# Keys and values two sequences ahead, one piece of one-hots on ScalarE, bias rows as three bfloat16 parts

## The diff under test

There are three parts. (1) Keys and values are projected, split and shifted two sequences ahead of their use, in four buffers, with two semaphores for the shifting transfers; ScalarE makes the middle part that GpSimd made. (2) Piece 0 of each sequence's one-hots is made by ScalarE, in two halves of 1,024 columns, as Square(place - partition) and then Relu(1 - that). (3) Four of the bias products use three bfloat16 parts of the bias in three rows and a bfloat16 matrix of three rows of ones; the parts are made once by GpSimd in the first stage.

```diff
+        for b in range(GB):
+            prepare(0, b)
+        own = core.const["part_rows"]
+        nc.gpsimd.tensor_copy(part[0], core.bias_all).then_inc(split, 1)
...
+        nc.gpsimd.tensor_tensor(core.all_parts, part[0], part[2], ALU.add).then_inc(core.parts_set, 1)
+        with p.Fori(1, G) as g:
...
-                    ins = nc.tensor.matmul(out, core.ones_row, core.bias["ffn0"], start=False, stop=True)
+                    ins = nc.tensor.matmul(out, core.three_rows, core.bias_parts["ffn0"], start=False, stop=True)
...
-    kvs = [arena.take(3 * GT, BF16) for _ in range(2)]
+    kvs = [arena.take(3 * GT, BF16) for _ in range(GB)]
...
         def split_kv(g, b):
-            p.wait_ge(kvd.sem, kvd.at(g, b + 1))
             k4 = parts(b)
-            nc.gpsimd.tensor_tensor(k4[:, 1, 0], kvr, ones[:, 0:1].to_broadcast([P, 2 * P]), ALU.mult).then_inc(kvl.sem, 1)
             p.wait_ge(kvl.sem, kvl.at(g, 2 * b + 1))
             nc.gpsimd.tensor_tensor(k4[:, 2, 0], kvr, k4[:, 1, 0], ALU.subtract).then_inc(kvl.sem, 1)
...
         def step(g, b):          # GpSimd
+            if more(g, b + 3):
+                turn_in(g, b + 3)
             if more(g, b + 2):
-                turn_in(g, b + 2)
-            if more(g, b + 1):
-                split_kv(g, b + 1)
+                split_kv(g, b + 2)
...
         def step(g, b):          # SyncE
-            if more(g, b + 1):
-                shift_kv(g, b + 1)
             if more(g, b + 2):
+                shift_kv(g, b + 2)
                 spread_places(g, b + 2)
...
         def sample(g, n):        # TensorE
             if m == 0:
-                t.wait_ge(kvx.sem, kvx.at(g, 32 * (b + 1)))
+                t.wait_ge(kvx[b % 2].sem, kvx[b % 2].at(g, 32 * (b // 2 + 1)))
             if m % 2 == 0:
                 t.wait_ge(gc.sem, gc.at(g, c - 3))
-                t.wait_ge(hot.sem, hot.at(g, c + 1))
+                k = m // 2
+                if k < BY_ACT:
+                    t.wait_ge(hota.sem, hota.at(g, b * BY_ACT + k + 1))
+                else:
+                    t.wait_ge(hot.sem, hot.at(g, b * (NK - BY_ACT) + k - BY_ACT + 1))
...
-                if m == 1 and more(g, b + 1):
-                    project_kv(g, b + 1)
+                if m == 1 and more(g, b + 2):
+                    project_kv(g, b + 2)
...
         def high_part(g, b):     # ScalarE
             a.wait_ge(kvp.sem, kvp.at(g, b + 1))
-            a.wait_ge(gat.sem, gat.at(g, (b - 1) * OCTS))
+            a.wait_ge(gat.sem, gat.at(g, (b - 3) * OCTS))
             nc.scalar.activation(parts(b)[:, 0, 0], bank[6][:, 0:2 * P], ACT.Copy).then_inc(kvh.sem, 1)
+
+        def middle_part(g, b):
+            a.wait_ge(kvd.sem, kvd.at(g, b + 1))
+            nc.scalar.activation(parts(b)[:, 1, 0], kvr, ACT.Copy).then_inc(kvl.sem, 1)
...
+        def squares(g, b, k, half):
+            if half == 0:
+                a.wait_ge(landed[b % 2][k].sem, landed[b % 2][k].at(g, 16 * (b // 2 + 1)))
+            nc.scalar.activation(halves(b, k, half), halves(b, k, half), ACT.Square, bias=token, scale=-1.0) \
+                .then_inc(sq.sem, 1)
+
+        def hits(g, b, k, half):
+            a.wait_ge(sq.sem, sq.at(g, 2 * (b * BY_ACT + k) + half + 1))
+            ins = nc.scalar.activation(halves(b, k, half), halves(b, k, half), ACT.Relu, bias=ones[:, 0:1], scale=-1.0)
+            if half == 1:
+                ins.then_inc(hota.sem, 1)
...
+            if more(g, b + 2):
+                high_part(g, b + 2)
+            copy_values(g, b, 0)
             if more(g, b + 1):
-                high_part(g, b + 1)
-            copy_values(g, b, 0)
+                squares(g, b + 1, 0, 0)
             copy_values(g, b, 1)
+            if more(g, b + 2):
+                middle_part(g, b + 2)
+            if more(g, b + 1):
+                squares(g, b + 1, 0, 1)
...
             copy_values(g, b, 2)
+            if more(g, b + 1):
+                hits(g, b + 1, 0, 0)
...
             copy_values(g, b, 3)
-
+            if more(g, b + 1):
+                hits(g, b + 1, 0, 1)
...
             key_products(g, b, 0)    # VectorE
-            if more(g, b + 1):
-                rest_part(g, b + 1)
-                onehot(g, b + 1, 0)
+            if more(g, b + 2):
+                rest_part(g, b + 2)
...
-                if more(g, b + 1):
+                if k >= BY_ACT and more(g, b + 1):
                     onehot(g, b + 1, k)
```

More of the change, by code:

```diff
@@ L282, in stage_attention0 @@
     aoT = arena.take(P)
+    N = sum(BIAS_ROWS.values())
+    left = arena.take(N)
+    part = [arena.take(N, BF16) for _ in range(3)]
+    split = core.sem("a0_split")
     w_in = core.sem("a0_w_in")
@@ L326, in prepare @@
                 .then_inc(ct.sem, 1)
-        with p.Fori(0, G) as g:
+        for b in range(GB):
+            prepare(0, b)
+        own = core.const["part_rows"]
+        nc.gpsimd.tensor_copy(part[0], core.bias_all).then_inc(split, 1)
+        p.wait_ge(split, 1)
+        nc.gpsimd.tensor_tensor(left, core.bias_all, part[0], ALU.subtract).then_inc(split, 1)
+        p.wait_ge(split, 2)
+        nc.gpsimd.tensor_copy(part[1], left).then_inc(split, 1)
+        p.wait_ge(split, 3)
+        nc.gpsimd.tensor_tensor(part[2], left, part[1], ALU.subtract).then_inc(split, 1)
+        p.wait_ge(split, 4)
+        for i in range(3):
+            nc.gpsimd.tensor_tensor(part[i], part[i], own[:, i:i + 1].to_broadcast([P, N]), ALU.mult).then_inc(split, 1)
+        p.wait_ge(split, 7)
+        nc.gpsimd.tensor_tensor(part[0], part[0], part[1], ALU.add).then_inc(split, 1)
+        p.wait_ge(split, 8)
+        nc.gpsimd.tensor_tensor(core.all_parts, part[0], part[2], ALU.add).then_inc(core.parts_set, 1)
+        with p.Fori(1, G) as g:
             for b in range(GB):
@@ L581, in pe @@
         fns["pe"](t)
+        t.wait_ge(core.parts_set, 1)
         t.wait_ge(w_in, 16)
@@ L651, in stage_attention1 @@
     PIECE = H * P
+    BY_ACT = 1
     SCALE = 0.5 / DH ** 0.5
@@ L695, in stage_attention1 @@
     kvl = core.counter("a1_kvl", 2 * GB)
-    kvx = core.counter("a1_kvx", 32 * GB)
+    kvx = [core.counter(f"a1_kvx{i}", 16 * GB) for i in range(2)]
     kzero = core.sem("a1_kzero")
@@ L699, in stage_attention1 @@
     landed = [[core.counter(f"a1_landed{i}{k}", 16 * GB // 2) for k in range(NK)] for i in range(2)]
-    hot = core.shared_counter("att_ex", GB * NK, G)
+    hot = core.shared_counter("att_ex", GB * (NK - BY_ACT), G)
+    sq = core.counter("a1_sq", GB * 2 * BY_ACT)
+    hota = core.counter("a1_hota", GB * BY_ACT)
     gat = core.shared_counter("att_av", NO, G)
@@ L715, in parts @@
     def parts(b):
-        return kvs[b % 2].rearrange("p (s i n) -> p s i n", s=3, i=2)
+        return kvs[b % GB].rearrange("p (s i n) -> p s i n", s=3, i=2)
     def load(s):
@@ L770, in pool @@
         turn_in(0, 1)
+        turn_in(0, 2)
         split_kv(0, 0)
+        split_kv(0, 1)
         step(0, 0)
@@ L776, in sp @@
     def sp(s):
-        s.wait_ge(kzero, 2)
+        s.wait_ge(kzero, GB)
         def shift_kv(g, b):
             s.wait_ge(kvl.sem, kvl.at(g, 2 * (b + 1)))
-            s.dma_start(parts(b)[0:MOST, :, 1], parts(b)[1:MOST + 1, :, 0]).then_inc(kvx.sem, 16)
-            s.dma_start(parts(b)[MOST:P - 1, :, 1], parts(b)[MOST + 1:P, :, 0]).then_inc(kvx.sem, 16)
+            s.dma_start(parts(b)[0:MOST, :, 1], parts(b)[1:MOST + 1, :, 0]).then_inc(kvx[b % 2].sem, 16)
+            s.dma_start(parts(b)[MOST:P - 1, :, 1], parts(b)[MOST + 1:P, :, 0]).then_inc(kvx[b % 2].sem, 16)
         def spread_places(g, b):
@@ L801, in sp @@
         spread_places(0, 0)
+        shift_kv(0, 1)
         spread_places(0, 1)
@@ L825, in offsets @@
                 nc.tensor.matmul(out, qpT[:, i * P:(i + 1) * P], woff, start=True, stop=False)
-                ins = nc.tensor.matmul(out, core.ones_row, core.bias["a1_off"], start=False, stop=True)
+                ins = nc.tensor.matmul(out, core.three_rows, core.bias_parts["a1_off"], start=False, stop=True)
             ins.then_inc(off.sem, 1)
@@ L840, in project_kv @@
             nc.tensor.matmul(out, cT[:, at:at + P], wkv, start=True, stop=False)
-            nc.tensor.matmul(out, core.ones_row, core.bias["a1_kv"], start=False, stop=True).then_inc(kvp.sem, 1)
+            nc.tensor.matmul(out, core.three_rows, core.bias_parts["a1_kv"], start=False, stop=True).then_inc(kvp.sem, 1)
         def turn_rows(g, b):
@@ L879, in project_out @@
             nc.tensor.matmul(bank[7][:, P:2 * P], cxT, wo, start=True, stop=False)
-            nc.tensor.matmul(bank[7][:, P:2 * P], core.ones_row, core.bias["a1_out"], start=False, stop=True) \
+            nc.tensor.matmul(bank[7][:, P:2 * P], core.three_rows, core.bias_parts["a1_out"], start=False, stop=True) \
                 .then_inc(yd.sem, 1)
@@ L907, in pe @@
         project_kv(0, 0)
+        project_kv(0, 1)
         turn_q(0, 0)
@@ L917, in act @@
         a.wait_ge(w_in, 48)
-        a.wait_ge(kzero, 2)
+        a.wait_ge(kzero, GB)
```

(40 more changed lines are left out.)

4 lines of the change are left out of this document (2 added, 2 removed).

## The program it belongs to

```python
K = jnp.einsum('bmd,ed->bme', k, Wk) + bk
V = jnp.einsum('bmd,ed->bme', v, Wv) + bv
Qp = jnp.einsum('bqd,ed->bqe', q, Wq) + bq
off = jnp.einsum('bqd,ed->bqe', Qp, Woff) + boff        # 16 heads x 5 samples
...
loc_x = jnp.mod(ref + off + loc, sign_lens[:, None, None, None])
ix = ...                                                # loc_x scaled to rows of K
x0 = jnp.floor(ix); dx = ix - x0; i0 = x0.astype(jnp.int32); i1 = i0 + 1
sk = 0.5 * (w0 * _gather_pad0(Kh, i0) + w1 * _gather_pad0(Kh, i1))
sv = 0.5 * (w0 * _gather_pad0(Vh, i0) + w1 * _gather_pad0(Vh, i1))
scores = jnp.einsum('bhqd,bhqkd->bhqk', Qh / math.sqrt(HD), sk)
attn = jax.nn.softmax(scores, axis=-1)
ctx = jnp.einsum('bhqk,bhqkd->bhqd', attn, sv)
return jnp.einsum('bqd,ed->bqe', ctx, Wo) + bo
```

## Where the time went without the edit

| what | before |
|---|---|
| median of 3 runs, us | 2919.96 |
| profiled execution, us | 2911.52 |
| its span, us | 2909.7 |
| busy share of the span: TensorE, VectorE, ScalarE, GpSimd | 69%, 55%, 32%, 40% |
| one-hots on VectorE (L1055): count, busy us, mean ns | 160, 165.6, 1047 |
| sampling products on TensorE (L863): count, busy us, mean ns | 7680, 218.6, 179 |
| copies of sampled values on ScalarE (L946): count, busy us | 160, 61.5 |
| middle part on GpSimd (L740): count, busy us, mean ns | 32, 32.9, 1027 |

### One profiled run, no edit

How to read it: one execution, slowest core, us unless ns; L and a number is a source line. 1 busy time by engine, 2 the same in 40 slices (tenths; PEclk the granted TensorE clock), 3 DMA queues, 4 the chain that set the end, 5 groups by cost and what they waited for, 6 DMA issues and landing times.

```text
span 2909.7 us, 67644 instructions
## 1 busy us (share of the span) xinstructions
PE 1996.3 (69%) x21992; PEld 1611.6 (55%) x21993; DVE 1587.1 (55%) x4478; ACT 926.5 (32%) x2717; POOL 1172.3 (40%) x1231
## 2 busy tenths in 40 slices
PE   3999857887882795599999964955333275877760
PEld 2666647787772464377777753643222144766650
DVE  3666569999975334655555554445565651222225
ACT  2333212221222242356666621312222113444430
POOL 1000123333335444222222223221677763777771
PEclk9999868888885898599999975985555578898985
DMA  2000035665543122000000031112111333333326
GB/s 84 1 0 1 6 124 194 199 210 194 190 158 127 48 72 85 16 1 0 0 0 0 0 134 49 34 43 83 44 49 49 89 95 87 104 96 97 98 54 260
DMA packets 149020, 231.02 MB, mean 79 GB/s; under 512 B 32815, under 2 KB 109163, under 8 KB 147243
## 3 DMA queue, kind: packets, MB, share of 16 engines
q1 hardware_dynamic: 123747, 181.87, 19.8%
q0 software_dynamic: 25088, 46.59, 4.8%
HBM read 172.82 MB, written 60.02 MB: 80 GB/s over the span
## 4 chain that ended last, share of the span: by engine, by line
PE 39%; issue 19%; DVE 14%; POOL 14%; ACT 6%; DMA 4%; SPq 2%; DVEq 1%; POOLq 0%; ACTq 0%
POOL m_sorted_x L1985 8%; POOL m_y L2008 4%; ACT scratch L1435 3%; PE psum L2138 3%; PE psum L1324 2%; PE psum L2132 2%; PE psum L432 2%; PE psum L2158 2%; PE psum L1333 2%; PE psum L1349 2%; PE psum L453 2%; PE psum L1377 2%; PE psum L863 2%; DVE scratch L2477 2%; DVE scratch L1055 1%
## 5 line engine op out<-in xcount | busy, mean ns | idle before, releaser
L1985 POOL DMA_INDIRECT m_sorted_x<-scratch x352 | 342.7, 973 | 128.5 <-issue 103.7
L2454 DVE COPY scratch<-psum 88x512 f32<-88x512 f32 (+2 forms) x156 | 107.3, 688 | 419.6 <-PE psum L2145 414.1
L2008 POOL DMA_INDIRECT m_y<-xnT,scratch x224 | 220.2, 983 | 220.2 <-ACT xnT L2250 142.7
L863 PE MATMUL psum<-scratch 128*128 128x32 bf16 x7680 | 218.6, 179 | 69.7 <-issue 34.2
L1220 POOL TENSOR_TENSOR scratch<-scratch 128x1024 f32<-128x1024 f32 x64 | 121.4, 1897 | 351.9 <-DVE scratch L1268 351.9
L863 PEld LDWEIGHTS psum<-scratch 128*128 128x128 bf16 x7680 | 214.1, 97 | 79.9 <-issue 70.0
L2138 PE MATMUL psum<-scratch,xnT 128*128 x784 | 187.6, 384 | 89.1 <-issue 60.9
L2008 POOL DMA_INDIRECT m_y<-scratch x200 | 196.6, 983 | 95.8 <-issue 47.9
L1435 ACT ACTIVATE scratch<-psum,scratch 128x128 f32<-128x128 f32 x512 | 179.7, 376 | 136.1 <-DVE scratch L1261 136.1
L2138 PEld LDWEIGHTS psum<-scratch,xnT 128*128 128x128 f32 x784 | 134.8, 209 | 116.6 <-issue 106.6
L2158 PE MATMUL psum<-scratch 88*128 (+2 forms) x1248 | 174.2, 284 | 26.7 <-DVE scratch L2454 9.3
(11 more groups left out here) (334 smaller groups left out, 4901.3 us busy)
## 6 DMA issues: line engine op xcount, KB each, us to landing
scratch<-a_places SPq DMA_DIRECT2D x160, 512.0 KB, 6.4
scratch<-m_sorted_x SPq DMA_DIRECT2D x432, 65.0 KB, 1.8
scratch<-m_y SPq DMA_DIRECT2D x16, 1024.0 KB, 5.6
scratch<-in_m_up SPq DMA_DIRECT2D x1, 5808.0 KB
m_sorted_x<-scratch POOLq DMA_INDIRECT x352
m_sorted_x<-in_m_pad SPq DMA_DIRECT2D x83, 65.0 KB, 2.5
scratch<-scratch SPq DMA_DIRECT2D x32, 168.0 KB, 2.6
scratch<-in_ctx SPq DMA_DIRECT2D x2, 2048.0 KB, 12.0
```

The lines of the kernel that those rows point to most:

```text
L863: ins = nc.tensor.matmul(sampled[c % 4][:, h * 4 * DH:(h + 1) * 4 * DH], hots[b % 2][:, at:at + P], k5[:, s, :, :, h * DH:(h + 1) * DH], s ...
L1985: nc.gpsimd.indirect_dma_start(out=sorted_x, out_offset=bass.IndirectOffsetOnAxis(ap=index[i][:, n:n + 1], axis=0), in_=staged[i][:, n * R ...
L2008: nc.gpsimd.indirect_dma_start(out=y_rows, out_offset=bass.IndirectOffsetOnAxis(ap=y_index[q][:, i:i + 1], axis=0), in_=ys[q % RING][:, i ...
L2454: nc.vector.tensor_copy(hTs[u % 2][0:rows], bank[6 + u % 2][0:rows, :]).then_inc(hc.sem, 1)
```

## Expected

VectorE was taken to bound the sampling stage; minus 4 us there, minus 5 us for the Fourier stage's bias products and about 4 us back for splitting biases in the first stage led to 2915 us, range 2882 to 2944.

## Measured

The edit cost 0.9% of the run time.

The kernel became 0.9% slower: 2946.88 us as the median of four runs (2945.04 to 2951.18) beside 2921.74 us before (four runs, 2915.26 to 2926.27); the ratio is 1.009, with a 95% interval of 1.0066 to 1.0113. The profiled execution of the changed kernel took 2948.17 us, its span is 2946.3 us.

A forecast was written before the change was run, and what follows sets the result against it.

The forecast's parts named there:

- VectorE bounds the sampling stage, and one one-hot less is worth up to 33 us: Sampling stage: VectorE loses one of five one-hots, 1,055 ns on average; about 33 us over 32 sequences were VectorE the only limit.
- TensorE's bias products and its wait for the shifting transfer are taken away, off VectorE's path: Sampling stage: TensorE gives up perhaps 1 us a sequence at bias products and no longer waits for the shifting transfer.
- The first one-hot comes out of ScalarE behind a copy that waits for VectorE's fourth key product, and this spends most of the saving again: Head of each sampling sequence: ScalarE finishes the one-hot behind its copy of piece 3; rest part 1.7 us later, less VectorE's saving.
- TensorE can start 2.0 us after the fourth product, the rest part follows 6.2 us later; ordinary sequences come out 0.5 us longer, some 1 us shorter, the stage 4 us shorter: Sampling stage: TensorE starts near 640.2 us, rest part near 646.4 us; sequences with index arithmetic 1 us shorter; stage minus 4 us.
- The Fourier stage gains 5 us, the split of the biases costs 4 us: Fourier stage: bias products allowed minus 5 us; first stage: splitting the biases gives about 4 us back.
- the slow way out: Sampling stage: the ScalarE chain lengthens three of four sequences by 1.2 us, time near 2948 us; slower given 0.33.

## Looking back

### Why the prediction was wrong

The forecast was 2915 us, within 2882 to 2944 us; the kernel took 2946.9 us, 25 us more than before. The main cause is the piece of one-hots that ScalarE makes: that part alone, put on the kernel before, cost 24 us (2942.7 us, ratio 1.0082, 1.0067 to 1.0098). In the changed kernel with the middle part made by GpSimd again (2945.2 us), giving the one-hots back to VectorE gave 26.6 us back (2918.6 us, no difference to the kernel before); with the middle part left on ScalarE it gave 13.5 us (2933.4 us).

- *VectorE bounds the sampling stage, and one one-hot less is worth up to 33 us.* The first half is right; the saving was overrated, and it was lost. The price of 1,055 ns is a mean over all one-hots. The first piece, which is the one taken away, took 0.75 us on average, so 32 of them are 24 us; over the whole sampling stage VectorE's busy time fell by 26 us. Its idle time rose by more: in 280 us of the stage it was 22 us before and is 47 us now, and a sequence takes 14.7 instead of 14.3 us.
- *TensorE's bias products and its wait for the shifting transfer are taken away, off VectorE's path.* Right. Keys and values two ahead with bfloat16 biases, and all else as before, took 2918.6 us (ratio 1.0002, 0.9991 to 1.0013); the biases alone took 2918.4 us.
- *The first one-hot comes out of ScalarE behind a copy that waits for VectorE's fourth key product, and this spends most of the saving again.* The mechanism was right: in the changed kernel TensorE's sampling products wait 56.0 us in 280 us for ScalarE's Relu, and VectorE's rest part 1.56 us a sequence for the high part, where it waited 0.59 us. With ScalarE's copy of the context sum moved behind the exponentials and the high part, TensorE still waited 50.6 us for the Relu, but VectorE's wait fell to 0.34 us and the sampling stage from 471.7 to 455.5 us. The same move on the kernel before took 6.4 us off that stage, so some 10 of its 14.3 us reach VectorE by this path: Relu, TensorE's first groups, context sum, its copy, exponentials, high part.
- *TensorE can start 2.0 us after the fourth product, the rest part follows 6.2 us later; ordinary sequences come out 0.5 us longer, some 1 us shorter, the stage 4 us shorter.* The step that failed is the size of this term and its sum over the stage. Over 24 sequences TensorE started 2.5 us after the product on average and the rest part came another 6.8 us later, 9.4 us after the product where 8.2 us were forecast. The forecast had read one sequence, in which the rest part stood 6.5 us after the product before the change. The time also goes into the first Relu half, 1.15 us of ScalarE's own program ahead of the copy, which the forecast left out. And its own sizes do not give minus 4 us: one kind of sequence in four 1 us shorter makes plus 4 us, two kinds make minus 8. Measured, no kind became shorter: the four kinds took 1.6, 0.1, 0.1 and 0.8 us longer on average, and the stage as a whole 14.3 us.
- *The Fourier stage gains 5 us, the split of the biases costs 4 us.* The Fourier stage gained 1.2 us: a bias product went from two passes of 275 ns to one of 219 ns, but TensorE then stood longer waiting for VectorE's additions (7.8 instead of 3.6 us). The first stage lost 6.3 us in the profile, because the split on GpSimd holds up VectorE's normalisation (ten instructions took 12.91 us where four had taken 1.19 us). That this loss counts in the time of the kernel is not shown: the kernel before with the new biases alone, split included, took no longer than without.
- *Not seen at all:* the head of the sampling stage, 6.2 us longer. About half goes with ScalarE's one-hots (with all of them on VectorE the head was 45.3 us long, against 48.6): the first sampling product waits for two squares and two Relus, 4.3 us, where one comparison of 0.75 us stood. The other half goes with keys and values two ahead (with them and the new biases alone the head was 45.4 us long, before 42.4). Four memsets instead of two stand ahead of GpSimd's reciprocal roots there (5.4 us instead of 2.7 us), but moving them behind the roots did not make the head shorter, since they then held up VectorE's normalisations (eight of them took 0.7 to 1.5 us instead of 0.35).

The forecast named the slow way out and priced it at 2948 us, within 1 us of what was measured. That the number is so near is luck: it put some 28 us into the sampling stage, which lost 14.3 us, and the other 11 us of the profile lie ahead of that stage, where it expected a gain of 1 us. The chain had been found, but its terms were read from one sequence. What stays open: how the middle part on ScalarE costs some 15 us when the one-hots are on VectorE (2933.4 against 2918.6 us). Issuing the places' transfers ahead of the shifting ones gave 2930.4 us, which is not clear of the first.

### What to carry to other kernels

Before work is taken from the busiest engine, ask whether the engine that takes it can finish it without waiting, in its program order, for the busiest engine. Here a copy paced by VectorE stood ahead of the one-hots, and the saving came back as a wait through three engines. Price the very instructions that are moved: a group's mean can be raised by others in it that are held up. Walk that loop once and add it up for every kind of step, with all that stands in the helper's queue. And look at the order within the helper: moving one ScalarE copy behind two others, with the rest of the kernel as it was before the change, made it 0.2% faster than that kernel (2913.9 us, ratio 0.9978, 0.9969 to 0.9988).

### What the runs showed of the hardware

GpSimd's products over 128x856 elements held VectorE's small instructions: ten normalisations of 128x128 took 12.91 us beside them, against 1.19 us for four without. When the split was moved to another place in the stage it held other VectorE instructions there (a cast of 128x64 took 1.52 us instead of 0.20 us), and the stage ended only 1.1 us earlier. The Trainium skill's page "SBUF — State Buffer" (section "Who interferes with whom") says that a VectorE operation in a two-port mode and GpSimd contend for a shared pair of ports, and that the loser blocks fully; the trace agrees in that six of the ten took 1.6 to 2.0 us, each about as long as the GpSimd instruction beside it (1.6 to 1.8 us), where one alone takes 0.35 us. That they ran in such a mode no trace here shows.

The same was seen at VectorE's comparisons over 128x2048 bfloat16 elements in the sampling stage: one alone took 0.75 us, and one beside GpSimd's 2.6 us product over 128x1280 elements 2.50 us.

A ScalarE instruction over 128x1024 bfloat16 with a bias per partition took 1,145 ns. The Trainium skill's page "ScalarE: Activation LUTs" (section "What ACT_TABLE_LOAD costs") gives about 280 ns plus 0.833 ns a column, which makes an estimate of 1,133 ns; the trace agrees. A half piece could have been priced more closely from it than from the 512-column row.

With cheaper bias products TensorE was busy 353.43 instead of 365.08 us in 450 us of the sampling stage, at a granted clock of 0.83 instead of 0.86; a pass of the context sum took 316 ns on average there, and 303 ns before. Over the sampling span of each profile the granted clock (a share of full speed, averaged) was 0.79 to 0.84 in the nine kernels with the cheaper products and 0.83 to 0.87 in the seven without. That the first leads to the second by way of the shorter busy time was not tried.
